# Routed experts: rows stored by token, input fetched and results written by a table made with products, plain loads in the combination

### What does this kernel compute?

```python
# first layer (one further shared expert works on every token)
probs = jax.nn.softmax(scores, axis=-1)
topv, topi = jax.lax.top_k(probs, K_ROUTE)
combine = combine.at[jnp.arange(T)[:, None], topi].add(topv)
combine = combine.at[:, :K_SHARED].add(1.0)
h = gelu(xf @ fc1_w[e] + fc1_b[e]); h = layernorm(h) * ln_w[e] + ln_b[e]
y = h @ fc2_w[e] + fc2_b[e]
out = jnp.einsum('te,etd->td', combine, y)
# second: top 2 of 16, hidden 768, x + sum of gate * (gelu(x @ W1[e] + b1[e]) @ W2[e] + b2[e])
# third: top 2 of 32, gates made to sum to 1, three products of hidden 512, 512, 64 and a last one to 192
```

### What does the change do?

- The normalised rows are stored once, in token order, by two plain stores of SyncE while they are made. The scatters are gone.
- The routing makes two tables: which token row each slot reads, and which result row it writes (token and pick; a padded slot writes to a row of its own). They are made from one-hot arrays on VectorE (the tile of each slot, and the place in it) and a chain of 24 or 16 products on TensorE that sum into one bank; VectorE then takes the tables from that bank.
- In the loop GpSimd fetches each tile's input by an indirect gather and writes each result by an indirect scatter, in the order input, result, input, result for a pair. VectorE copies the tile's column of the tables ahead of each. Every lag grows by one pair, so that the input is fetched a pair earlier.
- The result array is ordered by token and pick; the combination reads it with one plain load for each 128 tokens, issued by SyncE. GpSimd's gathers are gone there.
- One array is cleared ahead of time instead of two.

```diff
 C_K2 = C_K1 + 2
-C_N = C_K2 + 4
+C_ROW3 = C_K2 + 4
+C_ROW2 = C_ROW3 + 3 * NT
+C_OWN = C_ROW2 + 2 * NT
+C_N = C_OWN + 48
 
...
             self._logits(pe, NT - 1)
+
+    def store_rows(self, sp):
+
+        for half in range(2):
+            tiles = slice(half * NT // 2, (half + 1) * NT // 2)
+            sp.wait_ge(self.s_xn, tiles.stop)
+            sp.dma_start(self.T.rows_x.rearrange("(t p) d -> p t d", p=P)[:, tiles, :], self.T.xn[:, tiles, :]
+                         ).then_inc(self.route.s_rows, 16)
 
...
             def _(sp):
-                for slots in (T.slots_x, T.slots_y):
-                    sp.dma_start(slots.rearrange("(n p) d -> p n d", p=P),
-                                 T.zeros[:, :].unsqueeze(1).to_broadcast([P, slots.shape[0] // P, D])
-                                 ).then_inc(T.s_cleared, 16)
+                sp.dma_start(T.rows_y.rearrange("(n p) d -> p n d", p=P),
+                             T.zeros[:, :].unsqueeze(1).to_broadcast([P, U + 4 * NT, D])).then_inc(T.s_cleared, 16)
+                norm.store_rows(sp)
 
...
         with nc.Block() as block:
+            @block.sync
+            def _(sp):
+                norm.store_rows(sp)
+
             @block.tensor
...
                 self.load(sp, n, slice(u, u + 1), u)
+
+
+def whole_part(chain, dve, out, numbers, unit):
+
+    chain(dve.tensor_scalar(out, numbers, 1.0 / unit, 0.5 / unit - 0.5, ALU.mult, ALU.add))
+    chain(dve.tensor_scalar(out, out, ROUND, None, ALU.add))
+    chain(dve.tensor_scalar(out, out, ROUND, None, ALU.subtract))
 
...
         slot_of = sb("slot_of", [P, C, NT, E])
-        slot_f = sb("slot_f", [P, C, NT])
+        slot_f = sb("slot_f", [P, C * NT])
+        within = sb("within", [P, C * NT])
+        tile_at = sb("tile_at", [P, C * NT])
+        is_within = sb("is_within", [P, C * NT, P])
+        row_in_tile = sb("row_in_tile", [P, C * NT, m.tiles])
+        row_f = sb("row_f", [P, m.tiles])
+        part_f = sb("part_f", [P, m.tiles])
         past = sb("past", [1, m.tiles, E])
         map_f = sb("map_f", [1, m.tiles + 1])
         round_used = sb("round_used", [1, m.tiles // U])
-        s_c, s_sh, s_e, s_tk, s_rk, s_sl, s_map = sems(
-            nc, ctx, f"{name}r", "chain", "shifted", "exps", "taken", "ranks", "slots", "experts")
+        s_c, s_sh, s_e, s_tk, s_rk, s_rt, s_wi, s_row, s_map = sems(
+            nc, ctx, f"{name}r", "chain", "shifted", "exps", "taken", "ranks", "row_in_tile", "within", "rows", "experts")
         iota = T.consts[:, C_IOTA:C_IOTA + E]
...
                           start=True, stop=True).then_inc(s_rk, 1)
+                pe.wait_ge(s_rt, 1)
+                for n in range(C * NT):
+                    if n % NT == 0:
+                        pe.wait_ge(s_wi, n // NT + 1)
+                    mm = pe.matmul(T.ps[:, 0, 0:m.tiles], is_within[:, n, :], row_in_tile[:, n, :],
+                                   start=(n == 0), stop=(n == C * NT - 1))
+                mm.then_inc(s_row, 1)
                 if meanwhile:
...
                 weights.load_first(sp)
+                sp.wait_ge(m.s_rows, 32)
+                sp.wait_ge(T.s_cleared, 16)
 
...
                                         .to_broadcast([P, C, NT * E]), ALU.mult))
-                chain(dve.tensor_reduce(slot_f[:, :, :].rearrange("p c t -> p (c t)"),
-                                        slot_of[:, :, :, :].rearrange("p c t e -> p (c t) e"), AX_X, ALU.add))
-                dve.tensor_copy(m.slots[:, :, :], slot_f[:, :, :]).then_inc(s_sl, 1)
+                chain(dve.tensor_reduce(slot_f[:, :], slot_of[:, :, :, :].rearrange("p c t e -> p (c t) e"),
+                                        AX_X, ALU.add))
+
+                whole_part(chain, dve, tile_at[:, :], slot_f[:, :], P)
+                chain(dve.scalar_tensor_tensor(within[:, :], tile_at[:, :], -float(P), slot_f[:, :],
+                                               ALU.mult, ALU.add))
+                in_tiles = [P, C * NT, m.tiles]
+                chain(dve.tensor_tensor(
+                    row_in_tile[:, :, :], T.consts[:, C_IOTA:C_IOTA + m.tiles].unsqueeze(1).to_broadcast(in_tiles),
+                    tile_at[:, :].unsqueeze(2).to_broadcast(in_tiles), ALU.is_equal))
+                dve.tensor_tensor(row_in_tile[:, :, :], row_in_tile[:, :, :],
+                                  T.consts[:, m.col:m.col + C * NT].unsqueeze(2).to_broadcast(in_tiles),
+                                  ALU.mult).then_inc(s_rt, 1)
+                for k in range(C):
+                    part = slice(k * NT, (k + 1) * NT)
+                    dve.tensor_tensor(is_within[:, part, :],
+                                      T.consts[:, C_IOTA:C_IOTA + P].unsqueeze(1).to_broadcast([P, NT, P]),
+                                      within[:, part].unsqueeze(2).to_broadcast([P, NT, P]),
+                                      ALU.is_equal).then_inc(s_wi, 1)
 
...
                 dve.tensor_copy(m.expert_of[:, :], map_f[:, :]).then_inc(s_map, 1)
+
+                dve.wait_ge(s_row, 1)
+                chain(dve.tensor_scalar(part_f[:, :], T.ps[:, 0, 0:m.tiles], float(U * P), 0.0, ALU.subtract, ALU.max))
+                whole_part(chain, dve, part_f[:, :], part_f[:, :], m.stride)
+                chain(dve.tensor_copy(m.token_of[:, :], part_f[:, :]))
+                chain(dve.scalar_tensor_tensor(row_f[:, :], T.ps[:, 0, 0:m.tiles], 0.0,
+                                               T.consts[:, C_OWN:C_OWN + m.tiles], ALU.is_equal, ALU.mult))
+                chain(dve.tensor_tensor(row_f[:, :], row_f[:, :], T.ps[:, 0, 0:m.tiles], ALU.add))
+                chain(dve.tensor_copy(m.row_of[:, :], row_f[:, :]))
 
...
 
-            @block.gpsimd
-            def _(pool):
-                pool.wait_ge(s_sl, 1)
-                pool.wait_ge(T.s_cleared, 32)
-                for t in range(NT):
-                    for k in range(C):
-                        pool.indirect_dma_start(
-                            T.slots_x, bass.IndirectOffsetOnAxis(m.slots[:, k, t:t + 1], 0),
-                            T.xn[:, t, :], None).then_inc(m.s_scattered, 16)
-                pool.wait_ge(m.s_scattered, 16 * NT * C)
-
 
...
         with nc.Block() as block:
-            if bias is not None:
-
-                @block.sync
-                def _(sp):
-                    sp.dma_start(b[:, :], bias).then_inc(s_b, 16)
+            @block.sync
+            def _(sp):
+                rows = T.rows_y[U * P:U * P + m.stride * N_TOK, :].rearrange("(t p k) d -> p t k d", p=P, k=m.stride)
+                for t in range(NT):
+                    sp.dma_start(y[:, t, :, :], rows[:, t, 0:m.C, :]).then_inc(m.s_gathered[t], 16)
+                    if t == 0 and bias is not None:
+                        sp.dma_start(b[:, :], bias).then_inc(s_b, 16)
 
...
                 for t in range(NT):
-                    for k in range(m.C):
-                        pool.indirect_dma_start(
-                            y[:, t, k, :], None, T.slots_y,
-                            bass.IndirectOffsetOnAxis(m.slots[:, k, t:t + 1], 0)).then_inc(m.s_gathered[t], 16)
                     if t >= 3:
...
                 for t in range(NT):
-                    dve.wait_ge(m.s_gathered[t], 16 * m.C)
+                    dve.wait_ge(m.s_gathered[t], 16)
                     for k in range(m.C):
...
 U = 4
-LAG = 2
+LAG = 3
 
...
 
-    for i in range(2):
+    for i in range(3):
         for q in range(2):
             turn(i, q, first_pair=-2 * i)
-    with eng.Fori(2, rounds) as i:
+    with eng.Fori(3, rounds) as i:
         with eng.If(i < used):
...
 
+def one_of(n, body):
+    return lambda eng, at, tiles: body(eng, at, tiles[n:n + 1])
+
+
 class Loop:
...
         y = sb("y", [P, U, D])
-        s_x = sems(nc, ctx, f"{name}e", *[f"x{u}" for u in range(U)])
-        s_out = m.s_stored
-        s_tp, s_xs, s_1, s_ymm, s_y, s_one = sems(
-            nc, ctx, f"{name}e", "transposed", "xsT", "layer1", "y_products", "y", "ones")
-
-        def load_x(sp, at, tiles):
+        x_at, y_at = sb("x_at", [P, U], U32), sb("y_at", [P, U], U32)
+        s_x, s_out = m.s_x, m.s_stored
+        s_xi, s_waited, s_tp, s_xs, s_1, s_ymm, s_y, s_one = sems(
+            nc, ctx, f"{name}e", "x_places", "waited", "transposed", "xsT", "layer1", "y_products", "y", "ones")
+
+        def load_x(pool, at, tiles):
             for u in tiles:
                 if not at.first:
-                    sp.wait_ge(s_tp, at.after(u, back=U))
-                sp.dma_start(x[:, u, :], T.slots_x[bass.ds(at.i * (U * P) + u * P, P), :]).then_inc(s_x[u], 16)
+                    pool.wait_ge(s_tp, at.after(u, back=U))
+                wait_alone(pool, s_xi, at.after(u), s_waited)
+                pool.indirect_dma_start(x[:, u, :], None, T.rows_x, bass.IndirectOffsetOnAxis(x_at[:, u:u + 1], 0)
+                                        ).then_inc(s_x[u], 16)
+
+        def place_x(dve, at, tiles):
+            for u in tiles:
```

(52 more changed lines are left out.)

### What does the profiler show before the change?

The page is one execution under the profiler, slowest core; times in us unless marked ns, Lnnn a source line. Parts: engine busy times, 40 slices in busy tenths (PEclk is TensorE's granted clock), DMA queues, the critical chain, the costliest instruction groups (busy, mean ns, idle before and its releaser), DMA issues. The chain is left out here.

```text
span 1532.7 us, 22989 instructions
## 1 busy us (share of the span) xinstructions
PE 1215.7 (79%) x7352; PEld 940.2 (61%) x7352; DVE 653.2 (43%) x1682; ACT 447.2 (29%) x1059; POOL 276.0 (18%) x363
## 2 busy tenths in 40 slices
PE   6856996396299858807899999097688899999998
PEld 5634664175199726707899898034466344479998
DVE  3452553555011145431111111459243734669990
ACT  1323442042033214202223332033232423245430
POOL 1133333522311142240000000531211000000000
PEclk8866997587599957658999999588589899999999
DMA  7632883100579520044767774103100222212121
GB/s 244 217 112 86 252 252 94 47 2 4 178 247 301 180 72 1 1 172 156 262 236 250 260 268 160 46 13 52 21 1 3 112 78 83 75 62 83 62 83 42
DMA packets 86458, 186.65 MB, mean 122 GB/s; under 512 B 17895, under 2 KB 50251, under 8 KB 80110
## 3 DMA queue, kind: packets, MB, share of 16 engines
q1 hardware_dynamic: 76158, 164.04, 33.8%
q0 software_dynamic: 9792, 20.07, 4.0%
q10 hardware_dynamic: 432, 1.57, 0.3%
HBM read 159.25 MB, written 26.39 MB: 121 GB/s over the span
## 5 line engine op out<-in xcount | busy, mean ns | idle before, releaser
L2252 PE MATMUL ps<-kan_basis,kan_w 128*128 128x512 f32 x384 | 166.9, 598 | 8.9 <-DVE kan_basis L2232 8.9
L2260 PEld LDWEIGHTS ps<-kan_w,kan_basis 128*128 128x128 f32 x1024 | 166.4, 190 | 1.0 <-issue 1.0
L2260 PE MATMUL ps<-kan_w,kan_basis 128*128 128x192 f32 x1024 | 166.8, 326 | 0.3 <-PE ps L2260 0.3
L1382 PE MATMUL ps<-m_h,m2e_w 128*128 128x128 f32 x1152 | 134.1, 278 | 8.3 <-issue 7.6
L2232 DVE SCALAR_TENSOR_TENSOR kan_basis<-kan_knot,kan_spline 128x1024 f32<-128x1024 f32 (+1 forms) x112 | 107.0, 993 | 76.2 <-PE ps L2252 72.0
L1382 PEld LDWEIGHTS ps<-m_h,m2e_w 128*128 128x128 f32 x1152 | 132.2, 194 | 10.6 <-issue 9.6
L2252 PEld LDWEIGHTS ps<-kan_basis,kan_w 128*128 128x128 f32 x384 | 73.7, 192 | 101.7 <-issue 101.7
L1223 DVE COPY m2e_xsT<-ps 128x128 f32<-128x128 f32 x36 | 10.2, 283 | 180.9 <-PE ps L1212 180.9
L1412 ACT ACTIVATE m_h<-ps,m2e_w 128x128 f32<-128x128 f32 x144 | 41.1, 368 | 140.8 <-PE ps L1382 140.8
L236 PE MATMUL ps<-consts,xn 128*96 128x128 f32 x96 | 27.9, 397 | 59.3 <-DVE xn L200 59.3
L1043 POOL DMA_INDIRECT slots_x_out<-xn,m_slots x56 | 56.4, 1006 | 79.5 <-DVE m_slots L1004 63.3
(11 more groups left out here) (462 smaller groups left out, 2303.4 us busy)
## 6 DMA issues: line engine op xcount, KB each, us to landing
m2e_w<-in_e_w SPq DMA_DIRECT2D x36, 1154.0 KB, 7.7
m1e_w<-in_e_w SPq DMA_DIRECT2D x24, 576.0 KB, 5.5
kan_w<-in_kan_w SPq DMA_DIRECT2D x12, 1024.0 KB, 4.8
kan_w<-in_kan_w SPq DMA_DIRECT2D x16, 768.0 KB, 4.1
m0e_w<-in_e_w SPq DMA_DIRECT2D x32, 336.0 KB, 3.8
m0e_w<-in_e_w SPq DMA_DIRECT2D x32, 291.0 KB, 3.5
m1e_w<-in_e_w SPq DMA_DIRECT2D x24, 387.0 KB, 5.0
m2e_w<-in_e_w SPq DMA_DIRECT2D x36, 258.0 KB, 2.8
```

Of the source, the lines that this page charges most:

```text
L1382: mm = pe.matmul(out, w23[:, u, k * F + j * P:k * F + (j + 1) * P], h1[:, u, k * P:(k + 1) * P], start=(k == 0), stop=(k == FC - 1))
L2252: mm = pe.matmul(T.ps[:, 4 * half + j, :], w[:, i % WRING, k * HID + j * P:k * HID + (j + 1) * P], basis[:, b % RING, 0:HALF], start=start ...
L2260: mm = pe.matmul(T.ps[:, 4 * half + t, 0:D], basis[:, b % RING, c * HALF + t * P:c * HALF + (t + 1) * P], w[:, i % WRING, (2 * k + c) * D: ...
```

### How fast was the old version?

| | |
|---|---|
| busy share of the span | PE 79%, DVE 43%, ACT 29%, POOL 18% |
| HBM read, written | 159.25 MB, 26.39 MB |
| scatters in the three routings | 56, mean 1006 ns on GpSimd |
| expert tiles, by the loads of the first weights | 32, 24, 36 |
| first layer: scatters; first input load of the loop; last store; first gather | 98.54 to 129.6; 133.99; 249.65; 259.16 us |
| first layer: shared expert's last sum on VectorE | 124.83 us |
| first layer: last normalised row after the combination | 296.38 us |
| second layer: scatters; first store; last store; first gather | 381.04 to 401.3; 432.12; 527.24; 535.38 us |
| third layer: scatters; first store | 664.98 to 686.2; 719.47 us |
| norm of one tile on VectorE in the combination | 0.36 + 0.16 + 0.15 + 0.37 us |

### Did it help?

The kernel now needs 2.9% more time.

The changed kernel takes 1575.62 us (median of 4 runs, 1572.2 to 1584.38) against 1533.66 us: ratio 1.0288, 95% interval 1.0247 to 1.0328. It is 42 us slower. The profiled execution took 1577.68 us.

The account below looks back on a forecast made before the run. It took GpSimd's roots and issues to bound the first loop, TensorE and weights the other two, gathers the combinations. Routing -4 and +3, loops +8 and +2, combinations -21 gave -12 us: 1522 us, range 1500 to 1545.

Parts of the forecast that it names:

- 7.0 us a pair and plus 8 us: First layer's expert loop: GpSimd's roots and four indirect issues take 6.2 us, so 7.0 us a pair, 8 us more.
- 1 us each: Second and third expert loops, bound by TensorE and the weight stream: plus 1 us each for indirect stores.
- strongest counter-case: First loop: input fetches behind stores in GpSimd's queue set about 8.5 us a pair, 24 us more, ending at 1546 us.
- Perhaps 3 us lost: First layer's routing: the shared expert stands behind the new VectorE work, about 3 us lost.
- Second routing -4: Second layer's routing: scatters go, weight issues of some 14 us remain; loop starts perhaps 4 us earlier, not 20.
- Third routing 0: Third layer's routing: the first weights are largest there, so no change expected.
- Combinations -21: Three combinations: plain loads replace gathers, 2.4 us a tile for about 4; 11 us saved in the first, 5 in each other.

### Why was the prediction wrong?

The prediction said 1522 us, 12 us faster, with a range of 1500 to 1545; the kernel took 1575.62 us. Its chance for slower was 0.22.

**The main cause.** In the expert loops GpSimd's queue is served in order, and the change puts into it, for each pair of tiles, input fetch, result write, input fetch, result write. The second fetch of a pair therefore waits for a result of the same turn (the round of steps for one pair), and TensorE makes that result only after it has transposed the second input fetched in the turn before. Fetch, transposition, layer 2 (the second product, which gives the result), copy and write form a closed cycle: on average 10.2 us in the second loop, where a turn took 8.9 before, and 9.3 us in the first, where it took 6.47. With only the order changed, both inputs ahead of both results, the kernel took 1535.08 us instead of 1575.62 (ratios to the kernel before 1.0020 and 1.0288). With both results ahead of both inputs it took 1666.65.

**The step that failed.** The prediction priced the first loop by what GpSimd has to do: the two inverse roots for the norm inside the experts, and four indirect issues, 6.2 us, and under 1 us of waiting, hence 7.0 us a pair and plus 8 us. The work was priced about right; in a turn of 9.59 us GpSimd's roots and issues took 5.9. The wait was not: 2.31 us for the first result and 1.40 for the means and variances (moments) that the roots need. A queue that is not full can still set the pace if a wait stands in front of what another engine needs next. This had to be read from the order of the four issues against the order of TensorE's steps, not from their durations. The loop rose by 38.4 us. For the second and third loop the prediction added 1 us each, since TensorE and the weights bound them; the same cycle took 16.4 us in the second. The prediction named the mechanism as its strongest counter-case, "input fetches stand behind stores", but held it to the first loop and to 8.5 us a pair, 1546 us in all; it was 9.3 us a pair in the first loop and was there in the second too.

**The third loop.** It lost 9.1 us. 3.0 us of that lies ahead of the first write (27.7 us from the first input fetch to it, 24.7 before). Another 6 to 7 us is a second long turn: the trace after has two of 20.3 and 20.8 us, that of before one of 20.2, in each of which TensorE stands for 4 to 5 us with nothing that the profile names. With both inputs ahead of both results there was one of 22.4 us. What these are stays open.

**The first routing.** "Perhaps 3 us lost" was 8.4 us. The mechanism (the shared expert stands behind the new VectorE work) was right, but the prediction priced only VectorE's own work. The products that make the tables take 10.4 us on TensorE there, and VectorE waited 5.9 us for them before it went on to the shared expert, which began 13.8 us later in the routing than before. Not all of that reached the loop: before, the shared expert had been done at 125.2 us while the scatters ran to 129.6 and the loop began at 133.99.

**What held.** Second routing -4 predicted, -4.8 measured: the scatters left, the weight issues (13.7 us) remained. Third routing 0 and 0.4. Combinations -21 predicted, -24.0 measured, because plain loads let VectorE set the pace, 2.18 us a tile in the first in place of three gathers of 1.26 us and a root. The first two came close (-10.2 for 11, -4.4 for 5); the third gave -9.4 for 5, and why it gave more is not shown.

**The balance with the order mended.** With both inputs ahead of both results the combinations still gave 24.5 us and the second routing 3.8; the first routing took 8.5, the three loops 12.8, 2.2 and 4.8. So the idea itself, free of the cycle, ends within noise of the kernel before and not 12 us below: the first loop and the first routing took most of what the combinations saved. In that first loop a turn took 7.4 us on average. With the two roots also moved behind the two fetches it took 7.73, of which 6.05 were GpSimd's roots and issues in a row, and the kernel took 1542.71 us, a ratio of 1.0069. So the tightest loop stays slower than before in either order; how much of its 12.8 us the four indirect issues cost by themselves no run separates.

### What carries over to other kernels?

Before moving transfers of two kinds to one in-order queue, write down for each what it waits for and who waits for it, and follow the circle through the other engines; an engine with idle time in its turn can still set the pace (GpSimd was busy for 59 of 110 us in the slowed first loop). What fetches ahead goes ahead of what waits for results of the same turn. Where a saving trades a few issues at a stage's border for as many in every turn of a loop, price it in the tightest loop.

### What did the runs show of the hardware?

An indirect issue of 128 rows cost GpSimd about the same whether it gathered or scattered, mostly 0.94 to 1.05 us and a gap of 0.30, also with its places copied just ahead; the first of a row of scatters took 1.22 to 2.29 us. Its row ends long before its data is there: a fetch of the first loop was issued at 185.37 for 0.97 us, and TensorE, which waited for it, used it at 189.87. The Trainium skill, "Perfetto Trace Analysis", section "DMA Instruction — SWDGE (GPSIMD)", says that the profiled end of such an instruction is the end of writing its descriptors, not of the transfer; the trace agrees in that these rows came 3.5 us after the end of the issue. The indirect fetches took a little longer to land than plain loads of the same size had before: medians 3.4 against 3.1 us, 4.9 against 4.4 and 6.8 against 5.0 in the three loops.

In the first loop TensorE's granted clock fell with the waits for inputs, and what stood right behind a wait paid for it. Before, from 170 to 240 us, it was 1.00. After:

```profile
core 0: us, PE busy (x) PEld busy (x) DVE busy (x) ACT busy (x) POOL busy (x), PEclk, DMA share, GB/s
170.00:280.00 110.00, 87.12 (x360) 67.42 (x360) 48.31 (x184) 36.63 (x96) 59.35 (x70) 0.86 0.64 177
```

It was 0.96 with both inputs ahead of both results, 0.94 with the roots moved behind the inputs too, 0.77 with both results ahead of both inputs; full speed is 2.4 GHz, the lower level 1.2. The products of layer 2, which come straight after the wait for an input, took 326 ns each before, 443 ns after, 357 ns with the inputs ahead and 505 ns with the results ahead. With the roots moved the wait sat ahead of layer 1 instead: layer 2 was back at 326 ns, and the products of layer 1 rose from 485 to 555 and more. So in this loop a wait cost more than its own length: in its cycle the first half of layer 2 with the hand-over to the copy took 2.3 us. The second loop shows the other case: there TensorE waited 0.7 to 2.6 us a turn after the change, 1.2 on average (467 to 550 us), the clock stayed at 1.00, each product of layer 2 took 328 ns where it had taken 327, and the turn grew by about the wait, from 8.9 to 10.2 us.
